# Three MLP chunks and the cross projection's weights loaded amid the heads, and one batch row's projection, LN and modulation placed within the heads

### Which function is being tuned?

```python
shift_a, scale_a, gate_a, shift_m, scale_m, gate_m = split(silu(c) @ W_mod + b_mod, 6)
x = x + gate_a * (self_attention(ln(x) * (1 + scale_a) + shift_a) @ W_proj + b_proj)
q_c = ln(x) @ W_qc + b_qc
k_c, v_c = split(ln(context) @ W_kvc + b_kvc, 2)
x = x + softmax(q_c k_c^T * scale) v_c @ W_cproj + b_cproj
m = ln(x) * (1 + scale_m) + shift_m
x = x + gate_m * (gelu(m @ W_mlp1 + b_mlp1) @ W_mlp2 + b_mlp2)
```

### What does the change do?

- MLP chunk 0 is loaded ahead of the heads, chunks 1 and 2 and cproj's weights at head 13, chunks 3 to 6 and `mod5` at head 21; `mod4` moves to head 15. High parts of chunks 0 to 2 are made at heads 2, 4 and 16 to 19 (before: chunks 0 to 3, heads 21 to 28).
- The projection of cproj is done for batch row 0 at heads 21 to 24 (`cproj0`) and for row 1 at heads 30 to the end (`cproj1`), where one product of both rows stood before. Row 0's residual, turn, LN(x2), `mod 4` and modulation stand at heads 24 to 29.
- After the last head only row 1 is left: its LN works on one row, and its modulation is shared by ScalarE (two of four column blocks) and VectorE.
- In the start, the last context tile (82 rows) is loaded last instead of first and as 80 + 2 rows, its statistics come last, and four context tiles are turned ahead of the high parts of V's weights.
- Buffers move so that the regions above are free at the new times.

```diff
-ORDER = [CT - 1] + list(range(CT - 1))
+EVEN_ROWS = 80
...
     s.append(("ctx_ln", 0))
+    s += [("T", 0, t) for t in range(4)]
     high("v")
     s.append(("split", "v", 0))
-    s += [("T", 0, t) for t in range(3)] + [("split", "v", 1)] + [("T", 0, t) for t in range(3, CT)]
+    s += [("T", 0, t) for t in range(4, CT)] + [("split", "v", 1)]
...
 
     s += values(1, 0) + [("x1turn", 0), ("x1turn", 1), ("x1_ln",)] + values(1, 1) + values(1, 2) + [("xback", 0), ("xback", 1)]
     s += keys(1, 0, 0) + [("qc", 0), ("qc", 1), ("qc", 2), ("qc", 3), ("qstack",)]
+    load(0)
     s += keys(1, 0, 1) + keys(1, 1, 0) + values(1, 3)
 
     filler = (keys(1, 1, 1) + [x for f in (2, 3) for half in range(2) for x in keys(1, f, half)] + values(1, 4) + values(1, 5))
     stacks = {HPF * f + HPF - 1: ("kstack", 1, f) for f in range(FC)}
-    loads = {16: [0, 1], 17: ["mod5"], 18: ["cproj", "mod4"], 21: [2, 3, 4, 5, 6, 7]}
-    highs = {21: (0, 0), 22: (0, 1), 23: (1, 0), 24: (1, 1), 25: (2, 0), 26: (2, 1), 27: (3, 0), 28: (3, 1)}
-    later = {28: [("cproj", 0)], 30: [("cproj", 1)]}
+    loads = {13: [1, "cproj", 2], 15: ["mod4"], 21: [3, 4, 5, 6, "mod5"]}
+    highs = {2: (0, 0), 4: (0, 1), 16: (1, 0), 17: (1, 1), 18: (2, 0), 19: (2, 1)}
+    later = {21: [("cproj0", 0)], 22: [("cproj0", 1)], 23: [("cproj0", 2)], 24: [("cproj0", 3), ("x2add", 0)],
+             25: [("x2turn", 0), ("x2_st", 0)], 26: [("mod", 4), ("x2_rs", 0, 0), ("x2_rs", 0, 1)],
+             27: [("modturn", 4), ("x2_rs", 0, 2), ("x2_norm", 0)], 28: [], 29: [("x2back", 0)],
+             30: [("cproj1", 0)], 31: [("cproj1", 1)]}
...
     assert not filler
-    load(8, 9)
-    s += [("PV", UNITS - 1), ("ca", UNITS - 1), ("cproj", 2), ("cproj", 3)]
-    load(10, 11, 12, 13, 14, 15)
-    s += [("x2turn", 0), ("x2turn", 1), ("mod", 4)]
+    load(7, 8)
+    s += [("PV", UNITS - 1), ("cproj1", 2), ("ca", UNITS - 1), ("cproj1", 3), ("x2add", 1), ("x2turn", 1), ("x2_st", 1)]
+    load(9, 10, 11, 12, 13, 14, 15)
+    s.append(("mod", 5))
+    high(3)
+    s += [("x2_rs", 1, 0), ("x2_rs", 1, 1)]
     high(4)
+    s += [("x2_rs", 1, 2), ("x2_norm", 1)]
     high(5)
-    s += [("x2_ln",), ("modturn", 4), ("mod", 5)]
+    s += [("x2back", 1), ("modturn", 5)]
     high(6)
-    high(7)
-    s += [("x2back", 0), ("x2back", 1), ("modturn", 5)]
...
-    for c in range(4, 7):
+    for c in range(3, 6):
...
-        if c + 8 < MC:
-            high(c + 8)
         if c + 7 < MC:
-            split(c + 7)
+            high(c + 7)
+        if c + 6 < MC:
+            split(c + 6)
...
-                for t in ORDER:
-                    at, rows = TILES[t]
-                    sp.dma_start(c_raw[bt][0:rows, t, :], dram["ctx"][bt, at:at + rows, :]).then_inc(
-                        ctx0_landed[t] if bt == 0 else ctx1_landed, 16)
+                for t, (at, rows) in enumerate(TILES):
+                    for i, j in ((0, rows),) if rows == P else ((0, EVEN_ROWS), (EVEN_ROWS, rows)):
+                        sp.dma_start(c_raw[bt][i:j, t, :], dram["ctx"][bt, at + i:at + j, :]).then_inc(
+                            ctx0_landed[t] if bt == 0 else ctx1_landed, 16)
...
-                if n < 8:
+                if n == 0:
+                    sp.wait_ge(sm["qc_mm"], FC)
+                elif n < 7:
                     sp.wait_ge(sm["k_mm"], 4 * FC)
-                    if n >= 2:
+                    if n >= 3:
                         sp.wait_ge(sm["v_mm"], 2 * CT)
-                    if n >= 6:
-                        sp.wait_ge(k_landed[1][0], K_DMAS)
-                        sp.wait_ge(k_landed[1][1], K_DMAS)
-                elif n < 13:
+                elif n < 12:
                     sp.wait_ge(sm["ts_mm"], 2 * HEADS)
-                else:
+                elif n < 15:
                     sp.wait_ge(sm["ts_mm"], 2 * HEADS)
                     sp.wait_ge(sm["cpv_mm"], UNITS)
+                else:
+                    sp.wait_ge(sm["mod_mm"], 5)
                 sp.dma_start(w(n, "raw")[:], dram["w_mlp"][n]).then_inc(landed[n], 16)
             else:
-                if n in ("mod4", "cproj"):
+                if n == "cproj":
+                    sp.wait_ge(sm["k_mm"], 4 * FC)
+                    sp.wait_ge(k_landed[1][0], K_DMAS)
+                    sp.wait_ge(k_landed[1][1], K_DMAS)
+                elif n == "mod4":
                     sp.wait_ge(k_landed[1][2], K_DMAS)
                     sp.wait_ge(k_landed[1][3], K_DMAS)
                 elif n == "mod5":
-                    sp.wait_ge(sm["cpv_mm"], FC)
+                    sp.wait_ge(sm["v_mm"], 2 * CT)
+                    sp.wait_ge(sm["k_mm"], 4 * FC)
                 dst = mem[n + "_raw"] if n[:3] == "mod" else w(n, "raw")
                 sp.dma_start(dst[:], dram["w_chunks"][CHUNKS.index(n)]).then_inc(landed[n], 16)
 ...
+                if m == 4:
+                    pe.wait_ge(sm["neg_done"], HEADS)
+                elif m == 5:
+                    pe.wait_ge(sm["m_high0"], 1)
...
-            elif kind == "cproj":
+            elif kind == "cproj0":
+                f, = arg
+                pe.wait_ge(landed["cproj"], 16)
+                pe.wait_ge(sm["ca_added"], FC)
+                if f == 0:
+                    freed(LAST_OF["cross", EARLY_BANK])
+                product(pe, bank[:, EARLY_BANK, f * N:(f + 1) * N], lambda c: w("cproj", "raw")[:, c, f * P:(f + 1) * P],
+                        lambda c: ca[:, c, cols(0)], FC).then_inc(sm["c0_mm"], 1)
+            elif kind == "cproj1":
                 c, = arg
-                pe.wait_ge(landed["cproj"], 16)
                 pe.wait_ge(sm["ca_added"], FC + c + 1)
                 if c == 0:
                     pe.wait_ge(sm["neg_done"], HEADS)
+                    for at in (0, 1):
+                        freed(LAST_OF["late", at])
                 for f in range(FC):
-                    mm = pe.matmul(bank[:, CPROJ_BANK[f], 0:T], w("cproj", "raw")[:, c, f * P:(f + 1) * P], ca[:, c, :],
+                    mm = pe.matmul(bank[:, CPROJ_BANK[f], 0:N], w("cproj", "raw")[:, c, f * P:(f + 1) * P], ca[:, c, cols(1)],
                                    start=(c == 0), stop=(c == FC - 1))
                     if c == FC - 1:
-                        mm.then_inc(sm["c_mm"], 1)
+                        mm.then_inc(sm["c1_mm"], 1)
             elif kind == "x2turn":
                 bt, = arg
-                if bt == 0:
+                if bt == 1:
                     pe.wait_ge(sm["ctx_exp"], 2 * HEADS)
+                at = (EARLY_BANK, TS_BANK)[bt]
                 for f in range(FC):
-                    pe.wait_ge(sm["x2_ready"], f + 1)
-                    mm = pe.transpose(bank[0:N, TS_BANK + bt, f * P:(f + 1) * P], xt[:, f, cols(bt)], ident[:])
+                    pe.wait_ge(sm["x2_ready"], FC if bt == 0 else FC + f + 1)
+                    mm = pe.transpose(bank[0:N, at, f * P:(f + 1) * P], xt[:, f, cols(bt)], ident[:])
...
-                if bt == 1:
+                if bt == 0:
                     continue
-                act.wait_ge(sm["x2_back"], 1)
+                act.wait_ge(sm["x2_back"], B)
                 act.wait_ge(sm["mod_added"], 5)
-                for f in range(FC):
-                    last = act.activation(xm2[:, f, cols(bt)], bank[:, X2_BANK[bt], f * N:(f + 1) * N], ACT.Identity,
+                act.wait_ge(sm["m_split0"], 1)
+                for f in range(2):
+                    last = act.activation(xm2[:, f, :], bank[:, x2_bank(bt, f), f * N:(f + 1) * N], ACT.Identity,
                                           bias=mod[:, 3 * FC + f, bt:bt + 1], scale=mod[:, 4 * FC + f, bt:bt + 1])
-                last.then_inc(sm["xm2_ready0"], 1)
-                act.wait_ge(sm["xm2_ready0"], 1)
-                act.activation(m_parts[:, :, 0, cols(bt)], xm2[:, :, cols(bt)], ACT.Copy).then_inc(sm["m_high0"], 1)
+                last.then_inc(sm["xm2_ready1"], 1)
+                act.wait_ge(sm["xm2_ready1"], 1)
+                act.activation(m_parts[:, 0:2, 0, cols(bt)], xm2[:, 0:2, :], ACT.Copy).then_inc(sm["m_high1"], 1)
             elif kind == "hid":
...
-            elif kind == "x2_ln":
-                dve.wait_ge(sm["cpv_mm"], UNITS)
-                token_norm(2, lambda bt: bank[0:N, TS_BANK + bt, :], lambda bt: xn2[:, bt, :],
-                           lambda bt: dve.wait_ge(sm["x2_turned"], bt + 1))
+            elif kind == "x2_st":
+                bt, = arg
+                dve.wait_ge(sm["x2_turned"], bt + 1)
+                dve.bn_stats(stats_x[:, 2, bt, :], bank[0:N, (EARLY_BANK, TS_BANK)[bt], :]).then_inc(sm["st_x"], 1)
+                dve.wait_ge(sm["st_x"], 2 * B + bt + 1)
+                dve.bn_aggr(mean_var_x[:, 2, bt, :], stats_x[:, 2, bt, :]).then_inc(sm["mv_x"], 1)
+                dve.wait_ge(sm["mv_x"], 2 * B + bt + 1)
+            elif kind == "x2_rs":
+                bt, part = arg
+                own = slice(bt, bt + 1)
```

(88 more changed lines are left out.)

24 lines of the change are left out of this document (10 added, 14 removed).

### What does the profiler show before the change?

How to read it: one execution, slowest core, us unless ns; L and a number is a source line. 1 busy time by engine, 2 the same in 40 slices (tenths; PEclk the granted TensorE clock), 3 DMA queues, 4 the chain that set the end, 5 groups by cost and what they waited for, 6 DMA issues and landing times.

```text
span 274.2 us, 5339 instructions; the slowest of 8 cores (267.5 to 274.2 us)
## 1 busy us (share of the span) xinstructions
PE 232.4 (85%) x2074; PEld 207.4 (76%) x2074; DVE 150.2 (55%) x348; ACT 109.5 (40%) x240; POOL 62.3 (23%) x63
## 2 busy tenths in 40 slices
PE   0048999999999999999799989998369867999992
PEld 0046778658999998899689878887268747999992
DVE  0699420137567447622777775666121374987645
ACT  1042242144434333222244554457073074397530
POOL 0030000028100000000024432346155106347400
PEclk9999999999999999999999999998759985999998
DMA  5999999600055545304303545559990890000001
GB/s 145 276 324 358 327 301 277 229 18 0 2 137 136 92 108 142 85 0 111 69 2 96 135 112 128 132 184 284 319 318 27 234 367 17 0 2 0 0 2 60
DMA packets 13598, 38.09 MB, mean 139 GB/s; under 512 B 2790, under 2 KB 4966, under 8 KB 11758
## 3 DMA queue, kind: packets, MB, share of 16 engines
q1 hardware_dynamic: 13142, 37.64, 47.5%
q10 hardware_dynamic: 432, 0.11, 0.2%
HBM read 26.95 MB, written 0.41 MB: 100 GB/s over the span
## 4 chain that ended last, share of the span: by engine, by line
PE 62%; SPq 12%; DMA 11%; DVE 6%; ACT 5%; issue 2%; DVEq 0%; ACTq 0%
PE bank L271 9%; SPq L466 8%; DMA mlp_raw<-in_w_mlp_dram 6%; PE bank L278 5%; PE bank L806 5%; DMA c_raw<-in_ctx_dram 4%; PE bank L560 3%; PE bank L723 3%; PE bank L546 3%; PE bank L548 3%; PE bank L547 3%; PE bank L561 3%; PE bank L562 3%; SPq L485 2%; PE bank L279 2%
## 5 line engine op out<-in xcount | busy, mean ns | idle before, releaser
L1249 POOL TENSOR_TENSOR sums<-probs 128x300 f32<-128x300 f32 x32 | 27.2, 854 | 110.9 <-ACT probs L921 110.9
L1128 DVE TENSOR_REDUCE neg_top<-bank 100x1 f32<-100x724 f32 x32 | 28.8, 909 | 11.5 <-PE bank L698 11.0
L723 PE MATMUL bank<-q_stack,k_stack 104*128 104x100 f32 x192 | 26.1, 273 | 8.0 <-ACT probs L921 7.7
L723 PEld LDWEIGHTS bank<-q_stack,k_stack 104*128 104x128 f32 x192 | 25.6, 194 | 9.5 <-ACT probs L921 8.0
L921 ACT ACTIVATE probs<-bank 128x300 f32<-128x300 f32 x64 | 23.7, 419 | 22.1 <-PE bank L723 18.4
L522 PE MATMUL bank<-identity,c_raw 128*128 128x128 f32 (+1 forms) x48 | 8.5, 339 | 18.6 <-DVE c_raw L997 17.4
L1230 POOL TENSOR_TENSOR mlp_lo<-mlp_raw,mlp_hi 128x512 fp32r<-128x512 f32 x16 | 21.4, 1354 | 12.4 <-ACT mlp_hi L828 12.4
L560 PE MATMUL bank<-c_hi,wk_hi 128*128 128x362 f32 (+1 forms) x64 | 23.0, 360 | 0.4 <-DVE k_lo L1045 0.4
L522 PEld LDWEIGHTS bank<-identity,c_raw 128*128 128x128 f32 (+1 forms) x48 | 7.4, 184 | 19.1 <-issue 17.4
L828 ACT ACTIVATE mlp_hi<-mlp_raw 128x512 fp32r<-128x512 f32 x32 | 18.5, 621 | 6.4 <-DMA mlp_raw<-in_w_mlp_dram 6.4
L561 PE MATMUL bank<-c_lo,wk_hi 128*128 128x362 f32 (+1 forms) x64 | 21.0, 328 | 0.0
(11 more groups left out here) (156 smaller groups left out, 497.1 us busy)
## 6 DMA issues: line engine op xcount, KB each, us to landing
mlp_raw<-in_w_mlp_dram SPq DMA_DIRECT2D x16, 512.0 KB, 10.3
mod_raw<-in_w_chunks_dram SPq DMA_DIRECT2D x6, 1024.0 KB, 16.0
k_stack<-k_hi SPq DMA_DIRECT2D x48, 90.2 KB, 2.1
c_raw<-in_ctx_dram SPq DMA_DIRECT2D x10, 256.0 KB, 9.8
k_stack<-k_lo SPq DMA_DIRECT2D x24, 90.2 KB, 2.1
k_stack<-k_hi_late SPq DMA_DIRECT2D x16, 90.2 KB, 2.1
wv_raw<-in_w_chunks_dram SPq DMA_DIRECT2D x1, 1024.0 KB, 13.4
wq_raw<-in_w_chunks_dram SPq DMA_DIRECT2D x1, 1024.0 KB, 22.0
```

Source lines behind the costliest of these rows:

```text
L723: mm = pe.matmul(bank[0:n, TS_BANK + t // 3, (t % 3) * N:(t % 3 + 1) * N], k_stack[:, head, at_t:at_t + n], q_stack[:, head, cols(bt)], st ...
L1128: dve.tensor_reduce(neg_top[:, h:h + 1], bank[0:N, M_BANKS[h % 2]:M_BANKS[h % 2] + 2, 0:HALF], AX.XY, ALU.max, negate=True).then_inc(sm["n ...
L1249: pool.tensor_tensor(sums[:, h % SUM_BUFFERS], p[:, 0:3, :], p[:, 3:6, :], ALU.add).then_inc(sm["sum_done"], 1)
```

### What were the times without the change?

| | |
|---|---|
| time, median of 3 runs | 276.91 us (276.23 to 277.09) |
| profiled execution: its own time | 276.04 us |
| profiled execution: span of its slowest core | 274.2 us (cores 267.5 to 274.2) |
| PE busy | 232.4 us, 85% |
| DVE / ACT / POOL busy | 150.2 / 109.5 / 62.3 us |
| chain that ended last, by engine | PE 62%, SPq 12%, DMA 11%, DVE 6%, ACT 5% |

### What was expected?

It took TensorE to bound nearly the whole kernel, idle in three stretches where the change acts. Start -2, heads -2.5 and +4, stretch behind the last head -2.8 sum to -3.3 us, so 273.6 us, range 268.5 to 279.

### Did it help?

New time over old: 0.9886, so faster.

The changed kernel takes 274.05 us (median of 18 runs), the kernel before 276.67 us in the same sittings (18 runs). The ratio is 0.9886, 95% interval 0.9853 to 0.9919, so about 3.1 us less (1.14% of 276.67). The two medians lie only 2.6 us apart because they take in every run, while the ratio leaves out the slow ones, such as the kernel after's of 302.62 us. The profiled execution took 273.06 us, the span of its slowest core is 271.3 us (cores 264.4 to 271.3).

What follows compares the result with a forecast made beforehand.

Steps and rivals of the forecast that it cites:

- the stretch between the last head and the MLP: Behind the last head, 13.3 us before: one row's half-wide turn, LN and modulation and two high parts fewer save about 2.8 us.
- The start: Up to V's first matmul: the context should land some 3 us earlier, of which 2 us counted, as V's weights must land too.
- the guess that the 82-row context tile's DMA is the one that lags: In the start: the 82-row tile, issued first and landing late, is the suspect; sent last as 80 + 2 rows cures it.
- the time is kept through the middle: Between start and heads: the 2 us counted for the start enter the sum for the whole kernel undiminished.
- The heads: Heads of the cross-attention: 2.5 us saved with the clock, 4 us lost to TensorE work within heads 21 to 31.
- the saved wait: ScalarE in the heads: the old 6.04 us wait goes, a smaller one comes; 2.5 us saved with the clock.
- The new wait of ScalarE at head 16: Chunk 1's load stands behind a kstack issued until 171.3 and takes 5.7 us, so ScalarE would wait 4 us.
- the added work: TensorE in heads 21 to 31: about 9 us moved in or new, idle shares hide some 5, 4 us lost.

### Why the forecast came out nearly right, and where its steps missed

The main cause of the measured 3.1 us is the stretch between the last head and the MLP. It shrank from 13.3 to 9.9 us (median of the eight cores), because only one batch row's residual, turn, LN and modulation are left there. The rest nearly cancels: by the medians of the eight cores the changed kernel is 0.7 us ahead at the first head of the cross-attention, 0.5 us behind at the last reciprocal (the heads' last step on VectorE), 2.8 us ahead at the first MLP matmul and 3.1 us ahead at the end. The forecast gave the stretch 2.8 us, from the widths that halve and two high parts fewer on ScalarE; it measured 3.4. By the slowest cores' timelines the terms are: last reciprocal to the end of the turn, 5.5 to 4.1 us; from there until ScalarE is through its high parts, 5.7 to 4.5; modulation and high part of m, 2.0 to 1.2. Put back behind the last head, row 0's turn, LN and modulation made the stretch 6.8 us longer (16.7 against 9.9) and the kernel 3.1 points of ratio slower; about 1.3 of the 6.8 us came from the last modulation product, which that edit put behind row 0's work and which held up ScalarE's high parts. With two high parts more ahead of the modulation the stretch grew by 1.0 us (10.9). So ScalarE and VectorE end together in it: without the two high parts moved it would still have gained 2.4 us, and they give the last 1.0.

The start was forecast to give 2 us, by the guess that the 82-row context tile's DMA is the one that lags. The guess was right: sent last but whole, it made VectorE wait 3.74 us after five larger tiles had landed, the last statistics came at 14.6 instead of 11.0 us, and the kernel was back at 0.9986 of the time before. V's first matmul came 2.1 us earlier. But little of the 2 us counted is left later: 1.6 us at the V products of context 1, and 0.7 us at head 0. The step that failed is that the time is kept through the middle. The granted clock was at its lower level (1.2 GHz) in part of 20 to 26 us in 5 of 8 cores after, behind a wait of TensorE for V's high parts (1.87 us in the slowest core), and in none before; the first 0.5 us were lost between 21 and 38 us. It was there also in 4 of 8 cores with the old start put back, so it isn't the new start alone that brings it. The clock was low again in part of 133 to 139 us in 4 of 8 cores after, while TensorE waits for the query copies and for the maxima, and in none before; the next 0.9 us went there. In the five other kernels with the new tile order it was low around 134 to 142 us in two to four cores, in the one with the old start in none. With the old start put back the kernel took 0.9964 of the time before instead of 0.9886, 2.1 us; but the intervals overlap, and head 0 then came at 139.5 us where four kernels with the new start had it at 139.1 to 139.5. So the start gives 2 us at most, and by the stages under 1.

The heads were forecast to lose 1.5 us on balance: 2.5 saved on ScalarE's wait and the clock, 4 lost to TensorE's added work. From head 0 to the last reciprocal they lost 1.0 us (from 74.4 to 75.4), so the sum is about right, but its terms aren't, and that the sum holds is luck. The first term that failed is the saved wait. The new wait of ScalarE at head 16 was put at 4 us; it was 3.46 us (chunk 1's load issued at 171.61 and used at 177.35). What was missed is a second one, 1.39 us for chunk 2 at head 18, and the clock: at its lower level from 180.0 to 193.7 us in the slowest core, where TensorE is full. Over the eight cores ScalarE's waits add up to a median of 4.4 us where 4.0 stood, so nothing was saved on them. Heads 11 to 21, which now hold them, lost 5.9 us (2.3 and 3.6), and heads 21 to 31, where they and the low clock had stood, gained 4.2.

The second term that failed is the added work. The forecast counted 9 us of TensorE's work as moved into heads 21 to 31 or new. The profile after has about 9 us there (6.6 of projection, 2.6 of turns and `mod 4`), but the kernel before already did the first half of the projection of both rows in these heads, 4.6 us. Only some 4.5 us were added, and no loss shows there. So the forecast had the loss in the wrong term: it lay not in added work but in where the loads run, and in the clock behind the wait. When the high parts were made four heads later, ScalarE's wait was gone and TensorE stood 6.10 us (4.1 to 6.6 over the cores) at head 21 for the last K copies; with the loads issued from ScalarE's queue it stood 4.9 to 7.6 us for the K copies of the head group before. Both end no earlier than the changed kernel (0.9896 and 0.9951 against 0.9886). What these runs point to is 2 MB of weights on the same DMA engines as the K copies, whose median time to land rose from 2.1 to 5.1 us; a kernel without loads among these copies was not run, so it is not shown that the heads would then gain.

Open are why the clock falls in some cores at 133 to 139 us and not in others, and how much the heads would gain without loads amid the K copies.

### What carries over to other kernels?

Where two rows of a batch end in a serial chain, finish the first row's chain under the work of the second: the steps that grow with the rows halve (the turn's matmuls here from 1.66 to 0.91 us), but the ten short steps of the root take as long for one row as for both (1.9 and 2.0 us). Before a load is moved into a stage with small copies that TensorE waits for, add up bytes and time there, since taking away the wait that showed first here only brought out the next one. Before work is counted as added to a stage, look at what of it stood there already. Look at row counts of DMAs: one of 82 rows of 2 KB kept VectorE waiting 3.7 us behind five full tiles, 80 + 2 rows did not.

### What did the runs show of the hardware?

- A DMA of 82 rows (164 KB) is slower than one of 128 rows (256 KB). Sent first and whole it was used at 6.9 to 7.4 us in the kernel before, while in the kernel after full tiles sent first were used at 4.2 to 5.7 us; sent last and whole it kept VectorE waiting 3.74 us.
- Copies of 90 KB landed in 2.1 us (median) with little else under way and in 5.1 us beside 2 MB of weight loads; with the loads issued from a second queue it was 7.0 us.
- In the profiles of the experiments the granted clock was 0.81 for 4 to 15 us, beginning between 45 and 51 us, in four to eight of the cores. Its beginning (median of the cores that show it) was at 48.1 us with the old start put back, at 46.6 to 47.9 in the four with the new start, whose work was 1 to 2 us ahead, and at 49.9 with the 82-row tile sent last and whole; in the first two profiles it doesn't occur. What sets it wasn't looked into.
